# x and out moved by two plain DMAs a chunk, a search built of one-tensor instructions, route weights spread by DMA, and half of norms 3 and 4 centred by VectorE

## The chip, the cores and the metric

The program runs on all eight cores of one Trainium2 chip, and each core works alone on 2 of the 16 images. A core has TensorE (PE, matmuls), VectorE (DVE), ScalarE (ACT), GpSimd (POOL), a queue engine (SyncE, SP) that only issues transfers here, and 16 DMA engines between HBM and the on-chip memory. The metric is the device time of the slowest core, in microseconds (us), lower is better.

## The reference, cut to what matters

Two transformer-like layers over x of shape (16, 64, 56, 56). As the kernel computes it, with a token being one pixel with its 64 channels:

```python
# layer 0: token mixing by a channel scale, then eight experts with a top-2 gate
y = x.mean(axis=(2, 3)); amp = y / norm(y)               # per image
q = ((amp[:, inv] ** 2) @ zmat.T)[:, wires]
x = x + norm1(x) * sigmoid(relu(q) @ W.T)[:, :, None, None]   # norms are over the 64 channels
top2_vals, top2_idx = top_k(softmax(x2 @ gate_w + gate_b), 2)
for e in range(8):
    acc += cw[:, e] * (gelu(x2 @ W1[e] + b1[e]) @ W2[e] + b2[e])
# layer 1: four convolutions with signs as weights, then a routed feed-forward part
conv = concat(bconv 1x5, 1x5 dilated, 5x1, 5x1 dilated)  # 16 output channels each
weights = x4 @ wr + br
idx = top_k(weights, 512 of 1024 ...)                    # here: the 1567 highest of 3136 tokens
out = x + where(chosen, ffn(x4) * weight + x4, x4)       # a token that isn't chosen passes by
```

The setup's shapes (1024 tokens) stand in the small functions; the kernel works on 56 x 56 = 3136 tokens an image, and the chosen ones are those ranked among the first 1567.

## The kernel before, in words

**Tiling.** A core's two images lie on 128 partitions: partition 0 to 63 holds the 64 channels of the upper half of an image, partition 64 to 127 those of the lower half. An image has four chunks, so there are eight chunks k = 0 to 7 (image 0 is chunks 0 to 3). Six chunks are 8 rows of the picture in either half (448 columns, 4 tiles of 112 tokens), chunks 0 and 7 are 4 rows (224 columns, 2 tiles). `X0` (named x_in in the profile) is the input, `X1`, `X2`, `X3` are the sums after each part, `XN2` (norm2) is norm 2 of x, `XH4` norm 4, `FT` the feed-forward result, which lies in `X0`'s memory.

**Stages.** The work is cut into some 860 stages, and the text `STAGES` holds them in one order, written out by hand. Each of the five engines' programs walks that list and issues the stages that are its own, so the text sets the order on every engine; an `@n` names the PSUM bank. Semaphores guard data and banks. The stages of a norm (layer 1 to 4, chunk k) are: `tc` on PE (L699: the chunk turned to token-major and, with the matrix `center`, freed of its mean in one pair of matmuls a tile), `sq` on ACT (L556), `vsum` on DVE (L936), `rstd` on POOL (L501), `mulT` on DVE (L954), `back` on PE (L707) and `evac` or `split` on ACT (L569, L571, L582). For norm 1 `cfold` (L718) sums the four chunks of an image, a short chain on small tiles follows (`cz`, `cvec`, `cpow`, `cs`), and `x1` (L982) forms the first sum. Then `up`, `gelu`, `down`, `mulw`, `acc` (L785, L648, L793, L1059, L511) run for eight experts on each chunk, with the gate's weights spread over the partitions by `cast` DMAs on SP (L481) from a scratch in HBM. The fitting code for a stage `cen` (VectorE takes off the mean) exists but no `cen` stands in `STAGES`.

**The end of layer 1.** `conv` (L809), norm 4, `rlog` (L821: the route weight of all tokens, in rows), then a search for the 1567th highest weight of an image, 8 digits of 4 bits. A digit is `select` on DVE (compares all weights with 16 trial values, L1091), `count` on PE (L837) and `decide` on DVE (L1103, L1105). Image 0 is searched first, then image 1. `hits`, `ranks`, `mask`, `mspread` make the mask, `pick` (L1129) chooses in DVE and frees the bank, and `out` on SP (L486) stores a chunk. The feed-forward part runs beside it: `fup`, `fgelu`, `fdown`, `ffn`; `wspread` on PE (L864) and `wread` on ACT (L663) put a chunk's route weight on all 64 channels, `wmul` (L524) and `wadd` (L531) on POOL multiply and add.

**Transfers of x and out.** One DMA each moves both halves of a chunk. In HBM the access pattern has the two halves as its outermost dimension, then 64 channels, then 448 or 224 neighbouring elements:

```python
step = (true_row(1, k) - true_row(0, k)) * W
return bass.AP(t.tensor, IMAGE[k] * C * PIX + true_row(0, k) * W, ((step, HALVES), (PIX, C), (1, COLS[k])))
```

SP issues x chunk 0 to 3, const_late, x chunk 4 to 7, w_first, w_more, in this order; ACT issues const_early.

## Time and profile before

| | us |
|---|---|
| median of 3 runs | 274.92 (274.35 to 275.3) |
| the profiled execution's own time | 273.94 |
| its span on the slowest core (core 1) | 271.8 |
| spans of the other cores | 268.9 to 270.3 |
| PE busy | 214.1 (79%) |
| DVE, ACT, POOL busy | 158.3, 131.0, 140.3 |
| chain that ended last: PE, DVE, DMA, issue, SP's queue, POOL | 48%, 12%, 9%, 7%, 6%, 5% |

The profile is of one execution, on its slowest core; the span runs from the first to the last instruction, and 2.1 us of the execution's time lie outside it. A busy PE is not PE at its peak. The 40 slices of the span show PE at four tenths for the first five slices, at nine tenths in the middle, and at nothing in the last four, where only the DMA line has digits.

### The profile page before, as it was taken

The numbers are of one execution on the slowest core, as the hardware profiler recorded it, in microseconds if no ns is written. First come the engines' busy times: TensorE is split into PE (matmuls) and PEld (weight loads), VectorE is DVE, ScalarE is ACT, GpSimd is POOL, SyncE is SP. The second block draws the span as 40 slices with busy tenths as digits, with TensorE's granted clock in tenths as the row PEclk, the third lists the DMA queues.
The fourth block names the chain that finished last, engine by engine and source line by source line (L and its number), as shares of the span: only waits on it lengthen the run. The fifth ranks groups of instructions, "written<-read, shape, count | busy, mean of one in ns | idle before, by whom it ended". The sixth has DMA issues, their size and how long they took to land.

```text
span 271.8 us, 4488 instructions; the slowest of 8 cores (268.9 to 271.8 us)
## 1 busy us (share of the span) xinstructions
PE 214.1 (79%) x1438; PEld 118.6 (44%) x1438; DVE 158.3 (58%) x419; ACT 131.0 (48%) x225; POOL 140.3 (52%) x127
## 2 busy tenths in 40 slices
PE   4434488989999699999999999999989998880000
PEld 1324377855543243354445446656555444440000
DVE  1021233699989964566557535777798978870000
ACT  2010132568779364665847556288626853620000
POOL 5133223461577373978848656997737704831000
PEclk9999999999999999999999999999999999886555
DMA  1121150002179419894615122200000000011111
GB/s 38 54 81 51 57 198 2 0 2 56 53 157 232 98 34 226 199 223 87 166 38 136 19 52 68 70 0 2 0 2 0 5 0 1 10 42 46 48 51 42
DMA packets 11782, 17.97 MB, mean 66 GB/s; under 512 B 1136, under 2 KB 11504, under 8 KB 11760
## 3 DMA queue, kind: packets, MB, share of 16 engines
q1 hardware_dynamic: 11616, 17.56, 25.2%
q8 instruction: 12, 0.20, 0.3%
q10 hardware_dynamic: 144, 0.13, 0.2%
q14 instruction: 10, 0.08, 0.1%
HBM read 15.86 MB, written 1.82 MB: 65 GB/s over the span
## 4 chain that ended last, share of the span: by engine, by line
PE 48%; DVE 12%; DMA 9%; issue 7%; SPq 6%; POOL 5%; ACT 2%; POOLq 0%; DVEq 0%; ACTq 0%
PE bank L785 14%; PE bank L793 12%; PE bank L699 8%; DMA x_in<-x 6%; PE bank L707 5%; SPq L462 5%; PE bank L809 2%; POOL x L511 2%; DMA weight_bcast<-cw_scratch 2%; SPq L461 2%; PE bank L853 2%; DVE weighted L1059 1%; POOL x_in L524 1%; PE bank L864 1%; DVE route_tried L1091 1%
## 5 line engine op out<-in xcount | busy, mean ns | idle before, releaser
L511 POOL TENSOR_TENSOR x<-x,weighted 128x448 f32<-128x448 f32 (+1 forms) x64 | 64.4, 1024 | 29.3 <-DVE weighted L1059 28.2
L501 POOL TENSOR_TENSOR rstd<-var_sum,minus_half 112x8 f32<-112x8 f32 (+1 forms) x32 | 47.7, 1496 | 49.8 <-DVE var_sum L936 49.6
L648 ACT ACTIVATE gelu<-bank,w_first 128x896 f32<-128x896 f32 (+1 forms) x64 | 55.6, 913 | 35.3 <-PE bank L785 25.1
L785 PE MATMUL bank<-norm,w_first 64*128 64x448 f32 (+1 forms) x256 | 49.9, 514 | 1.4 <-DVE weighted L1059 0.8
L1059 DVE SCALAR_TENSOR_TENSOR weighted<-bank,w_first,weight_bcast 128x448 f32<-128x448 f32 (+1 forms) x64 | 38.2, 622 | 20.6 <-PE bank L793 10.5
L793 PE MATMUL bank<-gelu,w_more 128*64 128x448 f32 (+1 forms) x256 | 47.5, 502 | 1.7 <-DVE weighted L1059 1.3
L936 DVE TENSOR_REDUCE var_sum<-square 112x8 f32<-112x520 f32 (+1 forms) x32 | 19.8, 624 | 32.2 <-ACT square L556 31.9
L556 ACT ACTIVATE square<-bank 112x512 f32<-112x512 f32 (+1 forms) x32 | 17.1, 544 | 34.1 <-PE bank L699 33.9
L785 PEld LDWEIGHTS bank<-norm,w_first 64*128 64x128 f32 x256 | 22.3, 185 | 24.4 <-issue 23.4
L699 PE MATMUL bank<-const_early,x_in 128*112 128x128 f32 x56 | 14.3, 433 | 19.4 <-DMA x_in<-x 19.4
L793 PEld LDWEIGHTS bank<-gelu,w_more 128*64 128x64 f32 x256 | 16.5, 136 | 28.6 <-issue 27.1
L954 DVE SCALAR_TENSOR_TENSOR norm_tok<-bank,rstd 112x512 f32<-112x512 f32 (+1 forms) x32 | 19.7, 619 | 13.6 <-PE bank L707 9.1
L699 PE MATMUL bank<-const_early,x 128*112 128x128 f32 x168 | 23.3, 288 | 0.5 <-DVE weighted L1059 0.4
L699 PEld LDWEIGHTS bank<-const_early,x 128*112 128x112 f32 x168 | 20.5, 186 | 3.7 <-issue 3.0
L699 PEld LDWEIGHTS bank<-const_early,x_in 128*112 128x112 f32 x56 | 12.1, 303 | 21.9 <-issue 21.9
L707 PE MATMUL bank<-const_early,norm_tok 112*128 112x112 f32 x112 | 18.3, 298 | 0.3 <-DVE x L1064 0.2
L648 ACT ACTIVATE gelu<-bank,w_more 128x896 f32<-128x896 f32 (+1 forms) x16 | 14.3, 912 | 6.8 <-PE bank L785 4.7
L524 POOL TENSOR_TENSOR x_in<-x_in,route_bcast 128x448 f32<-128x448 f32 (+1 forms) x8 | 8.1, 1014 | 18.1 <-ACT route_bcast L663 12.2
L707 PEld LDWEIGHTS bank<-const_early,norm_tok 112*128 112x128 f32 x112 | 13.6, 162 | 6.6 <-issue 5.5
L785 PE MATMUL bank<-norm,w_more 64*128 64x448 f32 (+1 forms) x64 | 14.5, 558 | 0.0
L853 PE MATMUL bank<-gelu,w_more 128*64 128x448 f32 (+1 forms) x64 | 12.9, 526 | 0.0
L809 PE MATMUL bank<-stack,conv_stack 128*32 128x448 f16 (+1 forms) x224 | 11.3, 333 | 0.7 <-DVE stack L962 0.6
(132 smaller groups left out, 235.7 us busy)
## 6 DMA issues: line engine op xcount, KB each, us to landing
weight_bcast<-cw_scratch SPq DMA_DIRECT2D x48, 224.0 KB, 5.0
weight_bcast<-cw_scratch SPq DMA_DIRECT2D x14, 112.0 KB, 3.1
x_in<-x SPq DMA_DIRECT2D x6, 224.0 KB
out<-x SPq DMA_DIRECT2D x6, 224.0 KB
w_more<-more SPq DMA_DIRECT2D x1, 626.5 KB, 8.9
w_first<-weights SPq DMA_DIRECT2D x1, 596.0 KB, 13.3
const_late<-late SPq DMA_DIRECT2D x1, 254.5 KB, 12.8
x_in<-x SPq DMA_DIRECT2D x2, 112.0 KB
```

What stands on the lines that cost most here:

```text
L501: pool.tensor_tensor(tokens(RS, layer, k), tokens(VS, layer, k), HALF_NEG[0:TL, 0:groups(k)], ALU.pow).then_inc(s_rs, 1)
L511: pool.tensor_tensor(chunk(X2, k), chunk(X2 if e else X1, k), TMP[:, slot(TMP_RING, "mulw", k, e), 0:COLS[k]], ALU.add).then_inc(s_acc, 1)
L556: act.activation(SQ[:, n % SQ_RING, 0:groups(k), 1:C + 1], per_token(k, "tc", layer, k), ACT.Square).then_inc(s_sq, 1)
L648: frees(act.activation(G[:, n % G_RING, :, 0:COLS[k]], PS[:, BANK[up]:BANK[up] + 2, 0:COLS[k]], func, bias=bias[:, e:e + 1]), *up)
L699: last = pe.matmul(to, src, col["center"], start=True, stop=True)
L707: last = pe.transpose(bank(*stage)[:, j * TL:(j + 1) * TL], NTK[:, slot(NT_RING, "mulT", layer, k), j * P:(j + 1) * P], ident[0:TL, 0:TL])
L785: last = pe.matmul(PS[:, BANK[stage] + i, 0:COLS[k]], w[h, e, :], chunk(src, k)[h, :], start=True, stop=True)
L793: last = pe.matmul(wide(k, *stage)[C * i:C * i + C, :], W2E[:, e, :], G[:, HIDDEN["gelu", k, e] % G_RING, i, 0:COLS[k]], start=True, stop= ...
L853: last = pe.matmul(wide(k, *stage)[C * i:C * i + C, :], FW2[:, f, :], G[:, HIDDEN["fgelu", k, f] % G_RING, i, 0:COLS[k]], start=f == 0, st ...
L936: dve.tensor_reduce(tokens(VS, layer, k), SQ[:, slot(SQ_RING, "sq", layer, k), 0:groups(k), with_eps], AX.X, ALU.add).then_inc(s_vs, 1)
L954: frees(dve.scalar_tensor_tensor(NTK[:, n % NT_RING, 0:groups(k) * C].rearrange("p (g c) -> p g c", c=C), per_token(k, "tc", layer, k), 8. ...
L1059: frees(dve.scalar_tensor_tensor(TMP[:, n % TMP_RING, 0:COLS[k]], wide(k, "down", k, e), col["b2c"][:, e:e + 1], BCW[:, k % BCW_RING, e, 0 ...
```

## The change

1. **x and out.** `in_dram` now names one half, and each chunk is moved by two DMAs, one for partitions 0 to 63 and one for 64 to 127. Their patterns have 64 channels outermost on both sides. For image 0, SP issues the upper halves and ACT the lower ones, behind const_early; SP issues both for image 1. Who waits for a chunk waits for both.
2. **Search.** What took two tensors (SCALAR_TENSOR_TENSOR, TENSOR_TENSOR on 128 x 1) is now TENSOR_SCALAR with a scalar of each partition. The count of `decide` is added to 2^23, so its bits are read as an integer without the CAST, and constants cancel the mark.
3. **Route weights.** `wspread` and `wread` are gone. After `rlog_read`, SP stores the eight rows of an image to a scratch (`wstore`) and spreads them over 64 partitions a half with four DMAs (`wcast`) into the memory of `XN2`; `wcast` waits for the last `acc` of the image and for the store, and `wmul` waits for `wcast`.
4. **Centring.** `cen 3 0` to `cen 3 3` and `cen 4 0` to `cen 4 3` are in `STAGES`: for image 0 `tc` of norms 3 and 4 is a plain transpose (one instruction a tile where there were two matmuls), and DVE takes off the mean with a reduction and a SCALAR_TENSOR_TENSOR of the bank.
5. **STAGES** is written anew throughout. Table loads of ACT have a column of `WARM` each.

```diff
-        def in_dram(t, k):
-            step = (true_row(1, k) - true_row(0, k)) * W
-            return bass.AP(t.tensor, IMAGE[k] * C * PIX + true_row(0, k) * W, ((step, HALVES), (PIX, C), (1, COLS[k])))
+        def in_dram(t, i, k):
+            return t[IMAGE[k], :, true_row(i, k):true_row(i, k) + ROWS_OF[k], :].rearrange("c h w -> c (h w)")
...
-            for k in range(CHUNKS):
-                if k == QUARTERS:
-                    sp.dma_start(K2[:, :], late).then_inc(s_late, 16)
-                sp.dma_start(chunk(X0, k), in_dram(x, k)).then_inc(s_x[k], 16)
+            for k in range(QUARTERS):
+                sp.dma_start(chunk(X0, k)[HALF[0], :], in_dram(x, 0, k)).then_inc(s_x[k], 16)
+            sp.dma_start(K2[:, :], late).then_inc(s_late, 16)
+            for k in range(QUARTERS, CHUNKS):
+                for i, h in enumerate(HALF):
+                    sp.dma_start(chunk(X0, k)[h, :], in_dram(x, i, k)).then_inc(s_x[k], 16)
...
+                elif name == "wstore":
+                    im, = piece
+                    done(sp, "rlog", im, 0)
+                    done(sp, "rlog", im, 1)
+                    sp.dma_start(route_out[im], WR[0:P:TRIES, im, :]).then_inc(s_route[im], 16)
+                elif name == "wcast":
+                    im, = piece
+                    mine = range(QUARTERS * im, QUARTERS * im + QUARTERS)
+                    sp.wait_ge(s_acc, max(place("acc", k, E - 1) for k in mine) + 1)
+                    sp.wait_ge(s_route[im], 16)
+                    for i, h in enumerate(HALF):
+                        big, small = BIG[im], SMALL[im]
+                        rows = route_out[im].rearrange("(n i) t -> i n t", i=HALVES)[i]
+                        sp.dma_start(WB[h, AT_COL[big[0]]:AT_COL[big[-1]] + T].rearrange("p (n t) -> p n t", t=T),
+                                     rows[0:len(big)].unsqueeze(0).to_broadcast([C, len(big), T])).then_inc(s_wide[im], 16)
+                        sp.dma_start(chunk(WB, small)[h, :], rows[len(big):QUARTERS, 0:COLS[small]].to_broadcast([C, COLS[small]])).then_inc(
...
-                    sp.dma_start(in_dram(out, k), chunk(X3, k)).then_inc(s_out[k], 16)
+                    for i, h in enumerate(HALF):
+                        sp.dma_start(in_dram(out, i, k), chunk(X3, k)[h, :]).then_inc(s_out[k], 16)
...
-                    done(pool, "wspread", k)
-                    pool.tensor_tensor(chunk(FT, k), chunk(FT, k), WB[:, slot(WB_RING, "wread", k), 0:COLS[k]],
-                                       ALU.mult).then_inc(s_wmul, 1)
+                    pool.wait_ge(s_wide[IMAGE[k]], 2 * HALVES * 16)
+                    pool.tensor_tensor(chunk(FT, k), chunk(FT, k), chunk(WB, k), ALU.mult).then_inc(s_wmul, 1)
...
             act.dma_start(K1[:, :], early).then_inc(s_early, 16)
+            for k in range(QUARTERS):
+                act.dma_start(chunk(X0, k)[HALF[1], :], in_dram(x, 1, k)).then_inc(s_x[k], 16)
...
-                        link(dve.scalar_tensor_tensor(own[:, 3:4], digit, DIGITS[d - 1], own[:, 1:2], ALU.logical_shift_left,
-                                                      ALU.bitwise_xor))
+                        link(dve.tensor_scalar(asked, found, DIGITS[d - 1], later, SHL, XOR))
...
-                    link(dve.tensor_copy(digit, own[:, 2:3].bitcast(F32)))
...
-tc 1 0 @0; sq 1 0; vsum 1 0; rstd 1 0; tc 1 1 @1; tc 1 2 @2; tc 1 3 @3; tc 1 4 @4; sq 1 1; vsum 1 1; sq 1 2; vsum 1 2; sq 1
+tc 1 0 @0; sq 1 0; vsum 1 0; rstd 1 0; tc 1 1 @1; tc 1 2 @2; tc 1 3 @3; sq 1 1; vsum 1 1; sq 1 2; tc 1 4 @4; mulT 1 0; vsum
```

**SP's queue, whole, but for the middle.** Before, from the start of the program, and then from the last `cast` to the end (x_in is `X0`; const_late, w_first and w_more are tables):

```order
L462 DMA x_in<-x 128x1x224
L462 DMA x_in<-x 128x1x448 x3
L461 DMA const_late<-late 128x509
L462 DMA x_in<-x 128x1x448 x3
L462 DMA x_in<-x 128x1x224
L463 DMA w_first<-weights 128x1192
...
L486 DMA out<-x 2x64x224
L486 DMA out<-x 2x64x448 x6
L486 DMA out<-x 2x64x224
```

Now the same two places:

```order
L477 DMA x_in<-x 64x224
L477 DMA x_in<-x 64x448 x3
L478 DMA const_late<-late 128x509
L481 DMA x_in<-x 64x448 x6
L481 DMA x_in<-x 64x224 x2
L482 DMA w_first<-weights 128x1192
...
L506 DMA route_scratch<-route_rows 8x448
L515 DMA norm<-route_scratch 64x3x448
L517 DMA norm<-route_scratch 64x224
...
L523 DMA out<-x 64x448 x10
L523 DMA out<-x 64x224 x2
```

The chunks have become halves of 64 rows, and the route weights' five DMAs an image stand between the last `cast` and the stores of out.

**PE, norm 1.** Before, from the warm-up matmuls to `cfold 0` (bank is PSUM; norm_tok is what `mulT` wrote):

```order
L672 MATMUL bank<-idle_work 128x448 x8
L699 MATMUL bank<-const_early,x_in 112x128 x26
L707 MATMUL bank<-const_early,norm_tok 128x112 x10
L699 MATMUL bank<-const_early,x_in 112x128 x2
L707 MATMUL bank<-const_early,norm_tok 128x112 x4
L718 MATMUL bank<-sums,const_late 128x1 x4
```

Now:

```order
L701 MATMUL bank<-idle_work 128x448 x8
L728 MATMUL bank<-const_early,x_in 112x128 x18
L736 MATMUL bank<-const_early,norm_tok 128x112 x2
L728 MATMUL bank<-const_early,x_in 112x128 x4
L736 MATMUL bank<-const_early,norm_tok 128x112 x8
L728 MATMUL bank<-const_early,x_in 112x128 x2
L736 MATMUL bank<-const_early,norm_tok 128x112 x4
L728 MATMUL bank<-const_early,x_in 112x128 x4
L747 MATMUL bank<-sums,const_late 128x1 x4
```

The first `back` came behind chunks 5 and 6 of the input and now comes behind chunk 4; all eight `tc` still stand ahead of `cfold 0`.

**DVE, one digit of the second search.** Before, a digit without other work between (route_tried is the compare of all weights):

```order
L1103 TENSOR_SCALAR select_enough,select_base<-bank 128x16
L1105 CAST select_digit<-select_base 128x1
L1089 SCALAR_TENSOR_TENSOR select_base<-select_digit,select_base 128x1
L1091 TENSOR_SCALAR route_tried,select_count<-route_rows,select_base 128x448
L1094 SCALAR_TENSOR_TENSOR select_base<-select_digit,select_base 128x1
L1097 TENSOR_TENSOR select_base<-select_base,select_steps 128x1
```

Now:

```order
L1122 TENSOR_SCALAR select_enough,select_base<-bank 128x16
L1108 TENSOR_SCALAR select_base<-select_base 128x1
L1109 TENSOR_SCALAR route_tried,select_count<-route_rows,select_base 128x448
L1114 TENSOR_SCALAR select_base<-select_base 128x1
L1116 TENSOR_SCALAR select_base<-select_base,select_steps 128x1
```

One instruction fewer stands between the count and the next compare, and the two behind the compare read one tensor each.

## Rows read from the trace of the kernel before

**Rows 1.** Stretches, core 1: PE, PEld, DVE, ACT, POOL busy; PEclk, DMA share, GB/s.

```profile
0.00:41.30 41.30, 19.91 (x79) 15.74 (x79) 9.19 (x24) 7.70 (x17) 13.66 (x12) 1.00 0.23 79
41.30:60.00 18.70, 17.31 (x102) 13.52 (x102) 11.88 (x41) 8.89 (x26) 9.22 (x8) 1.00 0.00 1
60.00:230.00 170.00, 164.82 (x1156) 82.51 (x1156) 124.78 (x317) 107.86 (x165) 108.29 (x99) 1.00 0.33 77
230.00:246.30 16.30, 12.09 (x108) 6.87 (x104) 12.45 (x39) 6.53 (x18) 9.16 (x9) 0.89 0.08 26
246.30:271.80 25.50, 0.00 (x0) 0.00 (x0) 0.00 (x0) 0.00 (x0) 0.00 (x0) 0.50 0.13 47
```

**Rows 2.** Timeline, start: start us, us, engine line operation [idle before <-releaser].

```profile
1.24 3.17 PE L672 MATMUL bank<-idle_work 128*128 128x448 f16 x8 [1.24 <-DVEq L901]
...
7.10 1.16 PE L699 MATMUL bank<-const_early,x_in 128*112 128x128 f32 x4 [2.69 <-DMA x_in<-x]
...
11.66 2.02 PE L699 MATMUL bank<-const_early,x_in 128*112 128x128 f32 x8 [3.40 <-DMA x_in<-x]
...
13.72 0.60 ACT L556 ACTIVATE square<-bank 112x512 f32<-112x512 f32 x1 [5.04 <-PE bank L699]
14.35 0.69 DVE L936 TENSOR_REDUCE var_sum<-square 112x8 f32<-112x520 f32 x1 [5.21 <-ACT square L556]
15.12 1.65 POOL L501 TENSOR_TENSOR rstd<-var_sum,minus_half 112x8 f32<-112x8 f32 x1 [4.82 <-DVE var_sum L936]
...
35.04 2.02 PE L699 MATMUL bank<-const_early,x_in 128*112 128x128 f32 x8 [2.63 <-DMA x_in<-x]
...
41.29 1.84 PE L718 MATMUL bank<-sums,const_late 128*128 128x1 f32 x8 [0.77 <-issue]
```

**Rows 3.** DMA issues: out<-in, issuing queue, count, KB each, median us to landing.

```profile
weight_bcast<-cw_scratch SPq DMA_DIRECT2D x48, 224.0 KB, 5.0
...
out<-x SPq DMA_DIRECT2D x6, 224.0 KB
...
cw_scratch<-cw_rows SPq DMA_DIRECT2D x1, 112.0 KB, 2.2
```

**Rows 4.** Table by stretch, core 1, while `cast` DMAs run.

```profile
80.00:84.00 4.00, 4.00 (x26) 1.58 (x22) 3.79 (x10) 3.79 (x5) 1.21 (x1) 1.00 1.07 232
```

**Rows 5.** Instructions that write weight_bcast, SP's queue: ns to issue, min/median/max.

```profile
L481 SPq DMA_DIRECT2D weight_bcast<-cw_scratch x62: 573/590/1245, 64.1 to 172.1; - x62
```

**Rows 6.** Timeline, end: the stores of out and the last `pick`.

```profile
235.22 25.77 SPq L486 DMA_DIRECT2D out<-x  x8
...
245.86 0.41 DVE L1129 COPY_PREDICATED x<-bank,x_in 128x224 f32<-128x224 int32 x1 [1.17 <-POOL x_in L531]
```

**Rows 7.** Table by stretch, core 3, norm 1: its granted clock.

```profile
8.00:36.00 28.00, 11.21 (x45) 9.78 (x46) 4.46 (x8) 2.99 (x5) 7.57 (x5) 0.51 0.29 96
```

**Rows 8.** The chain that ended last: start us, us, what.

```profile
59.57 0.53 PE bank L707 x4
...
118.15 0.88 PE bank L699 x8
...
222.01 1.65 PE bank L864 x8
```

**Rows 9.** Timeline of the second search: first compare, one digit, last digit.

```profile
217.41 0.68 DVE L1091 TENSOR_SCALAR_CACHE_REDUCE route_tried<-route_rows,select_base 128x448 f32<-128x448 f32 x1
...
225.67 1.05 DVE L1097 TENSOR_TENSOR select_base<-select_base,select_steps 128x1 int32<-128x1 int32 x1
...
228.37 0.68 DVE L1091 TENSOR_SCALAR_CACHE_REDUCE route_tried<-route_rows,select_base 128x448 f32<-128x448 f32 x1
...
229.91 0.15 DVE L1105 CAST select_digit<-select_base 128x1 int32<-128x1 f32 x1
230.30 0.68 DVE L1091 TENSOR_SCALAR_CACHE_REDUCE route_tried<-route_rows,select_base 128x448 f32<-128x448 f32 x1
...
238.43 0.16 DVE L1107 SCALAR_TENSOR_TENSOR select_base<-select_digit,select_base 128x1 int32<-128x1 int32 x1
```

More of the change, by code:

```diff
@@ new lines @@
+count 0 2 @3; low 3 7; vsum 4 4; wstore 0; resid 2; fgelu 1 1; wcast 0; wmul 0; fdown 2 @6; rstd 4 4; ffn 2; decide 0 2;
+select 0 3; conv 5 @2; wadd 0; conv 6 @3; conv 7 @1; wmul 2; conv_read 5; count 0 3 @2; conv_read 6; tc 4 6 @3; sq 4 6; tc 4
+5 @6; mulT 4 4; conv_read 7; decide 0 3; vsum 4 6; fup 3 0 @1; rstd 4 6; select 0 4; fup 1 0 @4; count 0 4 @0; sq 4 5; vsum
+4 5; fgelu 3 0; back 4 4 @7; decide 0 4; select 0 5; columns 0 @1; tc 4 7 @2; mulT 4 6; fdown 3 @0; columns_read 0; rstd 4
+5; count 0 5 @3; fgelu 1 0; back 4 6 @1; sq 4 7; mulT 4 5; decide 0 5; vsum 4 7; back 4 5 @6; evac 4 5; select 0 6; wadd 2;
@@ new lines @@
+fdown 1 @3; count 0 6 @6; evac 4 6; rstd 4 7; mulT 4 7; evac 4 4; back 4 7 @7; ffn 1; wmul 1; rlog 1 0 @2; wadd 1; resid 6;
+evac 4 7; rlog 1 1 @7; decide 0 6; rlog_read 1 0; rlog_read 1 1; wstore 1; select 0 7; count 0 7 @3; fup 5 1 @5; decide 0 7;
+wcast 1; fup 6 1 @2; select 1 0; resid 3; hits 0; fgelu 5 1; count 1 0 @7; decide 1 0; select 1 1; fup 5 0 @4; ranks 0 @1;
+resid 7; count 1 1 @7; ffn 3; decide 1 1; fgelu 5 0; fup 6 0 @6; select 1 2; count 1 2 @0; decide 1 2; fgelu 6 0; select 1
+3; fdown 5 @4; count 1 3 @0; mask 0; ffn 5; fup 4 1 @5; fgelu 6 1; decide 1 3; wmul 3; mspread 0 @4; select 1 4; columns 1
@@ L198 @@
+7; pick 7; out 7
 """
```

232 lines of the change are left out of this document (109 added, 123 removed).

## The prediction

> **What bounds the kernel now.** The first view to read is the table by stretches [rows 1]. Three different kernels stand in it. From 60 to 230 us PE is busy for 164.8 of 170 us at a granted clock of 1.00: this stretch is PE's, and only PE work taken away shortens it. Up to 41.3 us PE is busy for 19.9 us and the other engines for less, while the DMA share is 0.23. From 246.3 us on no engine computes for 25.5 us, and DMA runs at a share of 0.13, 47 GB/s.
>
> The second view is the timeline of the start [rows 2]: each `tc` of norm 1 ends an idle time of PE whose releaser is the DMA of x. Chunk 1 is taken up at 11.66 and chunk 6 at 35.04, five chunks later: 4.7 us for each 224 KB, with const_late between, some 50 GB/s. The third is the timeline of the end [rows 6]: SP starts storing at 235.22, the last `pick` ends at 246.27, and the span ends at 271.8. The stores take 36.6 us for 1.6 MB, 4.5 us for each full chunk, wherever compute stands.
>
> A share of 0.13 of 16 engines is two engines, and 47 GB/s are then 23.5 GB/s each. The `cast` DMAs, 64 partitions on the outside, fill all 16 (share 1.07, 232 GB/s) [rows 4]. What sets x and out apart in the code is the dimension of two halves on the outside. So the two ends are bound by a shape, not by bytes.
>
> **1a. Loads of x.** New halves have the pattern of 64 rows that the `cast` and the scratch store have; the store of 64 rows by 448 lands in 2.2 us [rows 3]. Image 0 with const_early and const_late is about 1.2 MB, 5 us at 232 GB/s. The first chunk is two issues (0.59 us each [rows 5], on two queues) and 2.2 us: in at 3.5 to 4 us, while PE is in its warm-up matmuls until 4.41 [rows 2]. No later chunk is waited for. What is late next is norm 1 itself: four chunks of image 0 up to `cfold 0`. POOL is its slowest engine with 1.65 us a chunk [rows 2]: `tc 1 0` from 4.4, `sq` 0.4, `vsum` 0.4, first `rstd` at about 6.2 to 7.2; chunk 1 arrives there at 9 (its `tc` at 2.02 us, `sq` 0.60, `vsum` 0.69), and three `rstd` in a row end at about 14; then `mulT` 0.7, `back` 0.5, `evac` some 0.7: 16.2. If PE stays at the low level of 1.2 GHz, its eight `tc` (7 chunks' worth at 2.02) and four `back` come to 17.4 us behind 4.4, 21.8. Core 3 shows a granted clock of 0.51, the low level, over norm 1, but PE was busy for only 11.2 of those 28 us [rows 7]; now it runs without a gap behind the warm-up. At the high level a full `tc` is 0.88 us [rows 8]. I take 17.5, near the warm end, against 41.29 [rows 2]: **23.8 us** gained, bounds 19.5 and 25. The later order up to 60 us does the same work in nearly the same order; PE is busy there for 17.3 of 18.7 us, so if more of it fell on the high level up to 4 us more could go, and I count none. The weights' 1.2 MB come behind x at 8.4 us of issuing and are in by about 17, as `gcen` is reached; 2 us of wait here is the other bound.
>
> **1b. Stores of out.** Of 16 stores, eight (chunks 6, 5, 4, 7) come behind the last `mask`. A full `pick` is some 0.65 us (0.41 for 224 columns [rows 6]), an issue 0.55 to 0.59, two an `out`, so SP's issuing is what ends last: eight issues from the first of those picks are 4.6 us, the landing 2.2, and 1.7 us of that lie beside the other picks. The tail behind the last `pick` becomes 5 us instead of 25.5: **20.5 us** gained, bounds 18.5 (landing as slow as the 5.0 of a `cast`) and 22.
>
> **2. Search.** From the first compare of image 1 at 217.41 to the end of its last digit at 238.6 are 21.2 us [rows 9], 2.6 a digit. The undisturbed digit is 1.93 us (228.37 to 230.30). It loses the CAST, 0.15 and its link, 0.19 in all: 1.74, eight times 13.9, and two small operations more at digit 1: 14.3 is the floor, 21.2 the ceiling. The two-tensor operations behind the compare took up to 1.05 us instead of 0.16 when POOL had work in progress [rows 9], which made decide wait; with one tensor I expect 0.15 each time. PE still has a `fup` or `fdown` between two counts. I take 16.5: **4.7 us**. Behind the search, `ranks` no longer stands behind `fdown 6`; 7.7 us from there to the last `pick` become 6: **1.7 us** (0 to 2.5). Image 0's search gives DVE back some 4.5 us in a stretch where DVE isn't last; I count it as what pays for 4.
>
> **3. Route weights.** On PE `wspread` is 0.83 us a full chunk (two in 1.65 us [rows 8]). Three of eight stand ahead of the second search, in PE's own stretch: **2.1 us**. The others lie beside the search and are counted there. What is added: rows read, store 2.2 us, four issues 2.4 us, landing. An image is 0.8 MB of writes, 3.5 us at 232 GB/s, and a `cast` lands in 5.0 us [rows 3]: 10 to 12 us from the rows to `wmul`. SP holds nothing else then but the stores of out, 9 us later in the order. On POOL, however, `rstd 4 4`, `4 6`, `4 5`, `4 7` queue behind `wmul 0`. In PE's order some 9.5 us of matmuls stand between `rlog 0` and `tc 4 4`, and 18 us from there to `rlog 1`, while POOL needs 9.5 us from `wmul 0` to `rstd 4 7`. So I cost it at nothing, and a cover of about 5 us is what hides it; each us beyond delays the second search by one.
>
> **4. Centring.** A full chunk's `tc` is eight instructions in 0.88 us; a transpose of four is 0.53 [rows 8]. Seven chunks' worth (two norms, 14 tiles each) at 0.35: **2.5 us** off PE. DVE pays a reduction and a pass of the bank, nearest row `vsum` at 0.69 [rows 2], 1.4 us a chunk, 9.7 us in all. DVE is busy for 124.8 of 170 us in the middle [rows 1], so there is room on the average; if there were none, the bound is 9.7 us lost.
>
> **Sum**, against the profiled execution: 271.8 - 23.8 - 2.1 - 2.5 - 4.7 - 1.7 - 20.5 = 216.5 us of span. Outside the span lie 2.1 us: 218.6. The median of the runs is 1.0 above the profiled execution, which I carry half: **219 us**.
>
> **A rule that speaks against 1.** The rows show two engines for the old pattern and 16 for one with 64 outside [rows 1, 4]. The Trainium skill, "DMA: Bandwidth & Descriptors", Rules for kernel authors, says that two transfers to disjoint halves of the partitions serialize, since both spray over all 16 engines, and advises one transfer of 128 partitions. By that rule alone this change gives nothing at the ends, the third rival's 264. The same table says that an outermost dimension of c below 16 confines a DMA to c engines. By that rule the old DMAs ran on two, and the trace agrees with a share of 0.13; the first rule speaks of transfers that fill 16 already.
>
> **Rivals.**
> - *The middle gives nothing back.* Centring lands where DVE is last, or `wmul 0` holds the four `rstd` on POOL past their cover. For it: DVE is at 73% in the middle, and norm chains of image 0 get longer by 1.4 us a chunk. Against: 4.5 us of search leave DVE. Price: the 4.6 us of 3 and 4, and up to 6 more: 224 to 230, say 228.
> - *Norm 1 is better than counted.* PE at the high level through 41 to 60 as well, search at its floor: 6 us less, 213.
> - *The halves don't spread, so the change doesn't do what it says.* Loads stay at 4.7 us a chunk, compute ends 11 us earlier only (2.1 + 2.5 + 4.7 + 1.7), the stores start at 224 and take 36.6 us: 261 of span, 264. Against it: the store and `cast` rows of 64 partitions [rows 3, 4].
> - *Slower: PE's clock.* The middle holds some 160 us of PE work. If the waits that DVE's centring puts between matmuls made the chip grant the low level there, as it does on core 3 in norm 1 at 40% busy, the work would double, and 219 would become 379. It decides from a mean granted clock of 0.74 on: 160 / 0.74 - 160 = 56, all that is gained. Against: 1.00 at 97% busy [rows 1], and the change makes PE denser.
>
> **How the numbers follow.** Forecast, 214 to 224: 0.64. Middle gives nothing: 0.18. Better than counted: 0.12. Halves don't spread: 0.04. Clock: 0.01; others, 0.01, slower or the same by half. The range takes the forecast's bounds (norm 1 cold +4, stores +2, search +3; -6 below), and the second case: **211 to 231**. Faster by over 0.3% 0.98, the same within 0.3% (about what a measurement of this kernel can tell) 0.005, slower 0.015.
>
> **What would show it.** Right: the first `cfold` starts at 16 to 18; DMA share well over 0.13 in the first 15 us; PE waits for no x behind 5 us; 5 us between the last `pick` and the end; a digit at 1.75; PE over 95% busy in the middle. Wrong: PE idle with a releaser in DVE's centring or in POOL's `rstd` behind a wait for the route cast; `tc` at 2 us a chunk all through norm 1; a granted clock under 0.9 in the middle; out's stores still at 4 us a chunk, which alone would make the time 236 and more.

## The result and the profile after

| | before | after |
|---|---|---|
| median of the runs, timed beside each other, us | 275.11 (274.35 to 275.41) | 220.49 (220.15 to 221.29) |
| profiled execution, us | 273.9 | 220.15 |
| its span, us | 271.8 | 218.4 |
| PE busy, us | 214.1 | 198.3 |

The numbers after are of three executions; a fourth, 244.23 us, had the cores of one die at a lower clock and some 20 us longer, and executions like it are left out of all medians and ratios here. The ratio of the times is 0.8023, with a 95% interval of 0.799 to 0.8057. The forecast was 219 us, in a range of 211 to 231, with 216.5 us of span. The sum holds to 2 us; its terms don't all hold as well, so part of that closeness is luck.

First the table by stretches of the kernel after, core 1; columns as in [rows 1], to which these rows answer:

```profile
0.00:17.00 17.00, 13.10 (x78) 10.65 (x78) 7.68 (x22) 6.99 (x17) 11.69 (x11) 1.00 0.72 191
17.00:32.00 15.00, 13.53 (x84) 10.34 (x83) 11.44 (x32) 7.68 (x22) 9.17 (x8) 0.77 0.01 2
...
140.00:180.00 40.00, 39.77 (x358) 22.54 (x356) 33.53 (x82) 24.96 (x47) 28.44 (x24) 1.00 0.14 33
180.00:200.00 20.00, 18.34 (x94) 8.66 (x92) 14.18 (x59) 10.21 (x16) 12.43 (x13) 0.83 0.17 43
200.00:214.00 14.00, 9.44 (x100) 5.36 (x99) 10.37 (x37) 4.50 (x15) 7.64 (x8) 1.00 0.32 76
214.00:219.00 5.00, 0.00 (x0) 0.00 (x0) 0.00 (x0) 0.00 (x0) 0.00 (x0) 0.58 0.45 112
```

At the start DMA runs at a share of 0.72 and 191 GB/s instead of 0.23 and 79. The stretch without compute at the end is 6.5 us long instead of 25.5. Two rows show the granted clock below 1.00 while PE is at work: 17 to 32 us, and 180 to 200 us. The second one matters below.

The timeline of the start, which answers to [rows 2], and then how long its `tc` matmuls ran before and after 9.9 us (ns, min/median/max, first and last start):

```profile
5.73 6.22 PE L728 MATMUL bank<-const_early,x_in 128*112 128x128 f32 x36 [1.32 <-DMA x_in<-x]
...
7.92 1.02 POOL L538 TENSOR_TENSOR rstd<-var_sum,minus_half 112x4 f32<-112x4 f32 x1 [3.68 <-DVE var_sum L951]
...
10.04 8.04 POOL L538 TENSOR_TENSOR rstd<-var_sum,minus_half 112x8 f32<-112x8 f32 x5 [1.10 <-DVE var_sum L951]
...
14.35 0.96 PE L736 MATMUL bank<-const_early,norm_tok 112*128 112x112 f32 x8 [1.34 <-DVE norm_tok L969]
...
17.10 1.02 PE L747 MATMUL bank<-sums,const_late 128*128 128x1 f32 x8
```

```profile
L728 PE MATMUL bank<-const_early,x_in x18: 421/421/527, 5.7 to 9.5; 128*112 128x128 f32 x18
...
L728 PE MATMUL bank<-const_early,x_in x25: 272/273/313, 9.9 to 12.7; 128*112 128x128 f32 x25
```

PE waits once for x, 1.32 us, and then takes chunks 0 to 4 up in one piece, 36 instructions in 6.22 us. About half of them run as at the low level, although the row for 0 to 17 us gives the clock as 1.00: up to 9.9 us a `tc` matmul takes 421 ns and starts 0.21 us behind the one before, just as from 23 to 25 us, where the granted clock is 0.50; from then on it takes 273 ns and they start every 0.11 us. POOL then runs five `rstd` without a gap: it is the slowest engine of norm 1, as the prediction had it. `cfold 0` starts at 17.10.

DMA issues of the kernel after, columns as in [rows 3]:

```profile
out<-x SPq DMA_DIRECT2D x12, 112.0 KB, 2.3
x_in<-x SPq DMA_DIRECT2D x9, 112.0 KB, 4.6
...
x_in<-x ACTq DMA_DIRECT2D x3, 112.0 KB, 4.4
...
x_in<-x ACTq DMA_DIRECT2D x1, 56.0 KB, 4.4
```

And the timeline of the second search and the end, which answers to [rows 6, 9]; the last line has the 16 issues of out by themselves (ns, min/median/max):

```profile
186.76 0.68 DVE L1109 TENSOR_SCALAR_CACHE_REDUCE route_tried<-route_rows,select_steps 128x448 f32<-128x448 f32 x1 [0.16 <-ACT route_rows L625]
...
198.51 0.68 DVE L1109 TENSOR_SCALAR_CACHE_REDUCE route_tried<-route_rows,select_base 128x448 f32<-128x448 f32 x1
...
200.48 0.68 DVE L1109 TENSOR_SCALAR_CACHE_REDUCE route_tried<-route_rows,select_base 128x448 f32<-128x448 f32 x1
...
205.89 0.21 DVE L1125 TENSOR_SCALAR select_base<-select_base 128x1 int32<-128x1 int32 x1
...
204.06 12.38 SPq L523 DMA_DIRECT2D out<-x  x16
...
209.65 2.24 DVE L1146 COPY_PREDICATED x<-bank,x_in 128x448 f32<-128x448 int32 x4 [0.64 <-PE bank L892]
...
L523 SPq DMA_DIRECT2D out<-x x16: 466/582/1474, 204.1 to 215.9; - x16
```

The search runs from 186.76 to 206.1, 19.3 us. SP issues the 16 stores from 204.06 to 216.44. One issue is 0.58 us and the next starts 0.62 us behind it, but SP pauses for picks between the first eight. The last eight fill 210.59 to 216.44 without a pause; the first of them takes 1.47 us. The last pick ends at 211.89. With a landing of 2.0 us for the last one (a short chunk) that is the end of the span, 218.4.

The five stretches of the sum, predicted and measured (us; the last column adds up to 271.8 - 218.4 = 53.4, but for rounding):

| stretch | predicted | after | gain predicted | gain measured |
|---|---|---|---|---|
| to the first `cfold 0` | 41.3 to 17.5 | 17.1 | 23.8 | 24.2 |
| to the first compare of the second search | 2.1 + 2.5 less | 169.7 long, 176.1 before | 4.6 | 6.5 |
| second search | 21.2 to 16.5 | 19.3 | 4.7 | 1.9 |
| to the last pick | 7.7 to 6 | 5.8 | 1.7 | 1.9 |
| tail | 25.5 to 5 | 6.5 | 20.5 | 19.0 |

### The profile page after: what moved, and what is told of

It is laid out like the page before. It is cut to its first block, busy times and chain, and to the rows that moved or that the text cites. A ratio compares the mean times of both kernels' runs of the same rounds, so it can differ in the third digit from the quotient of the medians.

```text
span 218.4 us, 4372 instructions; the slowest of 8 cores (213.5 to 218.4 us)
## 1 busy us (share of the span) xinstructions
PE 198.3 (91%) x1378; PEld 106.9 (49%) x1378; DVE 160.5 (74%) x416; ACT 127.1 (58%) x217; POOL 140.4 (64%) x127
## 4 chain that ended last, share of the span: by engine, by line
PE 63%; DMA 13%; DVE 10%; SPq 4%; issue 3%; ACT 2%; POOL 1%; ACTq 0%; DVEq 0%
PE bank L814 17%; PE bank L822 13%; DMA weight_bcast<-cw_scratch 8%; PE bank L728 8%; PE bank L882 6%; PE bank L736 5%; PE bank L838 5%; SPq L500 4%; DMA cw_scratch<-cw_rows 3%; PE bank L866 2%; DMA x_in<-x 2%; DVE weighted L1074 2%; PE bank L726 2%; PE bank L850 1%; DVE norm_tok L969 1%
## 5 line engine op out<-in xcount | busy, mean ns | idle before, releaser
L548 POOL TENSOR_TENSOR x<-x,weighted 128x448 f32<-128x448 f32 (+1 forms) x64 | 65.0, 1030 | 28.5 <-DVE weighted L1074 26.1
L686 ACT ACTIVATE gelu<-bank,w_first 128x896 f32<-128x896 f32 (+1 forms) x64 | 56.3, 912 | 25.3 <-PE bank L814 17.1
L814 PE MATMUL bank<-norm,w_first 64*128 64x448 f32 (+1 forms) x256 | 50.5, 515 | 1.3 <-DVE weighted L1074 1.1
L1074 DVE SCALAR_TENSOR_TENSOR weighted<-bank,w_first,weight_bcast 128x448 f32<-128x448 f32 (+1 forms) x64 | 38.2, 621 | 17.5 <-PE bank L822 10.3
L822 PE MATMUL bank<-gelu,w_more 128*64 128x448 f32 (+1 forms) x256 | 47.6, 502 | 2.6 <-DVE weighted L1074 2.6
L736 PE MATMUL bank<-const_early,norm_tok 112*128 112x112 f32 x112 | 16.3, 272 | 1.7 <-DVE norm_tok L969 1.7
L728 PE MATMUL bank<-const_early,x 128*112 128x128 f32 x112 | 17.1, 301 | 0.2
L728 PEld LDWEIGHTS bank<-const_early,x 128*112 128x112 f32 x112 | 14.8, 197 | 3.3 <-issue 1.7
L561 POOL TENSOR_TENSOR x_in<-x_in,norm 128x448 f32<-128x448 f32 (+1 forms) x8 | 8.1, 1016 | 12.6 <-ACT x_in L692 10.2
L736 PEld LDWEIGHTS bank<-const_early,norm_tok 112*128 112x128 f32 x112 | 12.3, 149 | 5.8 <-DVE norm_tok L969 2.4
L882 PE MATMUL bank<-gelu,w_more 128*64 128x448 f32 (+1 forms) x64 | 13.8, 557 | 0.0
L609 ACT ACTIVATE norm<-bank 128x448 f32<-128x448 f32 (+1 forms) x16 | 7.5, 491 | 7.9 <-PE bank L736 7.9
L838 PE MATMUL bank<-stack,conv_stack 128*32 128x448 f16 (+1 forms) x224 | 11.2, 333 | 0.0
L728 PE MATMUL bank<-const_early,x_in 128*112 128x128 f32 x56 | 8.9, 326 | 1.3 <-DMA x_in<-x 1.3
```

Source lines behind the costliest of these rows:

```text
L548: pool.tensor_tensor(chunk(X2, k), chunk(X2 if e else X1, k), TMP[:, slot(TMP_RING, "mulw", k, e), 0:COLS[k]], ALU.add).then_inc(s_acc, 1)
L686: frees(act.activation(G[:, n % G_RING, :, 0:COLS[k]], PS[:, BANK[up]:BANK[up] + 2, 0:COLS[k]], func, bias=bias[:, e:e + 1]), *up)
L728: last = pe.matmul(to, src, col["center"], start=True, stop=True)
L736: last = pe.transpose(bank(*stage)[:, j * TL:(j + 1) * TL], NTK[:, slot(NT_RING, "mulT", layer, k), j * P:(j + 1) * P], ident[0:TL, 0:TL])
L814: last = pe.matmul(PS[:, BANK[stage] + i, 0:COLS[k]], w[h, e, :], chunk(src, k)[h, :], start=True, stop=True)
L822: last = pe.matmul(wide(k, *stage)[C * i:C * i + C, :], W2E[:, e, :], G[:, HIDDEN["gelu", k, e] % G_RING, i, 0:COLS[k]], start=True, stop= ...
```

## The experiments

Twelve kernels ran. Differences of time to the changed kernel are taken from the ratios to the kernel before, times 275.1 us.

### Loads of x as before

```
-            for k in range(QUARTERS):
-                sp.dma_start(chunk(X0, k)[HALF[0], :], in_dram(x, 0, k))...
...
+            for k in range(CHUNKS):
...
+                sp.dma_start(chunk(X0, k), pair_dram(x, k)).then_inc(s_x[k], 16)
```

(`pair_dram` is the pattern of before: the two halves outermost, 64 rows inside. All eight loads are on SP again, with const_late in the middle.)

> The changed kernel, with x loaded again by one DMA a chunk, the two halves outermost; all else as changed. Theory (the outermost dimension of two confines a load to two engines): chunks come every 4.7 us again, chunks 6 and 7 stand ahead of cfold 0 in PE's order, so cfold 0 is back at about 41 us instead of 17.1 and the time is 221 + 24 = 245 us, DMA share about 0.13 in the first 35 us. Rival (the rewritten order makes the front short, not the loads): cfold 0 at 25 to 30 us, time about 232 us.

Measured 246.4 us, one run: +25. Its first `cfold` starts at 41.2 us. The table by stretches of this kernel (core 4):

```profile
17.00:32.00 15.00, 7.23 (x32) 6.33 (x31) 3.88 (x6) 2.13 (x5) 4.91 (x3) 0.50 0.13 51
```

Share 0.13 and 51 GB/s are back, and with them a PE at half load at the low level. The gain at the front is the loads', not the order's.

### Stores of out as before

```
-                    for i, h in enumerate(HALF):
-                        sp.dma_start(in_dram(out, i, k), chunk(X3, k)[h, :])...
+                    sp.dma_start(pair_dram(out, k), chunk(X3, k)).then_inc(s_out[k], 16)
```

> The changed kernel, with out stored again by one DMA a chunk, the two halves outermost; all else as changed. Theory: eight stores take 36.6 us from the first issue at about 204 us, so the span ends at about 241 to 243 instead of 218.4: time 243 to 245 us, DMA share 0.13 behind 205 us. Rival (the tail was long because it started late, as part of a queue behind picks): time 221 to 228 us.

Measured 244.5 us: +24. The last pick ends at 213.95, the span at 242.7. This kernel's tail (core 2):

```profile
216.00:240.00 24.00, 0.00 (x0) 0.00 (x0) 0.00 (x0) 0.00 (x0) 0.00 (x0) 0.52 0.13 49
```

From the first issue at 206.12 to the end are 36.6 us, as before the change, though they start 29 us earlier: the stores' length doesn't depend on when they start.

### Two DMAs a chunk, halves outermost in each

```
         def in_dram(t, i, k):
+            step = (true_row(1, k) - true_row(0, k)) * W
+            return bass.AP(t.tensor, IMAGE[k] * C * PIX + true_row(0, k) * W + COLS[k] // 2 * i,
+                           ((step, HALVES), (PIX, C), (1, COLS[k] // 2)))
```

(the SBUF side is the same half of the chunk's columns, on all 128 partitions)

> The changed kernel, x and out with two DMAs a chunk as now, but each DMA is half of the columns of all 128 partitions, so that the two halves are outermost in each again. Same number of DMAs, same bytes, same queues. Theory (the outermost dimension decides): both ends as before the change, 221 + 24 + 23 = 268 us, share 0.13 at the ends. Rival (more and smaller DMAs in flight do it): 221 us, within 3. Between the two (each DMA is on two engines, but not on the same two): share 0.25, 235 to 245 us.

Measured 274.4 us, one run: all of the ends' gain is gone. Two rows of this kernel's table (core 2), start and tail:

```profile
17.00:32.00 15.00, 6.43 (x26) 5.53 (x26) 4.68 (x8) 2.13 (x5) 6.11 (x4) 0.50 0.14 48
...
242.00:268.00 26.00, 0.00 (x0) 0.00 (x0) 0.00 (x0) 0.00 (x0) 0.00 (x0) 0.53 0.14 44
```

Number of DMAs, bytes and queues are those of the changed kernel; what differs is the outermost dimension, and with it rows of half the length. Half the length alone can't be it, since the two kernels above had the full length and the same share of 0.13. So the outermost dimension decides, not that there are two DMAs. The Trainium skill, "DMA: Bandwidth & Descriptors", Rules for kernel authors, advises against two transfers to disjoint halves of the partitions; no run here shows its own case, a transfer that fills 16 engines. Here the one transfer had two outermost, and splitting it is worth 45 us (measured by itself in the next run). The run is 6 us slower than expected: rows of half the length run at 44 GB/s instead of 49, and `cfold 0` starts at 43.3.

### The kernel before, with the new loads and stores alone

The diff is the x and out part of the change, on the kernel before, with its own order.

> The kernel before, with its own order, search, route weights and centring, and only x and out as two plain DMAs a chunk. Theory (the ends are worth what the prediction gave them, in any order): 275.1 - 23.8 - 20.5 = 231 us, within 3. Rival (part of the gain at the front comes from the new order): 234 to 240 us. Rival (the middle also gains from weights that come earlier): under 228 us.

Measured 229.9 us, ratio 0.8342 (0.8292 to 0.8392): -45.6 us, 44.3 predicted for 1a and 1b. Rivals on the order and on the weights miss by 4 and 2 us. The start of this kernel (core 2) answers to the first row of the table above:

```profile
0.00:17.00 17.00, 13.51 (x73) 11.05 (x74) 6.79 (x21) 6.51 (x14) 10.95 (x10) 1.00 0.79 189
```

### One-tensor search code added to that kernel

```
-                        link(dve.scalar_tensor_tensor(own[:, 3:4], digit, DIGITS[d - 1], own[:, 1:2], ...))
+                        link(dve.tensor_scalar(asked, found, DIGITS[d - 1], later, SHL, XOR))
...
-                    link(dve.tensor_copy(digit, own[:, 2:3].bitcast(F32)))
```

> The kernel before with x and out as two plain DMAs a chunk (229.9 us) and now also the one-tensor search code, in the order of before. The prediction's term for the code, 4.7 us, was worked out in this order: 225 us. Rival (the code is worth 12 us, as it was when taken out of the changed kernel): 218 us. Rival (in the old order most of it is hidden by PE's work between two counts): 228 us or more.

Measured 224.7 us, ratio 0.8187 (0.8153 to 0.822): 4.3 us by the ratios, 5.2 by the medians, 4.7 predicted. The number agrees, the place does not. First compare of search 0, first compare of search 1 and last operation of search 1, first of the kernel above (core 2), then of this one (core 6):

```profile
170.47 0.68 DVE L1096 TENSOR_SCALAR_CACHE_REDUCE route_tried<-route_rows,select_base 128x448 f32<-128x448 f32 x1
...
195.98 0.68 DVE L1096 TENSOR_SCALAR_CACHE_REDUCE route_tried<-route_rows,select_base 128x448 f32<-128x448 f32 x1
...
216.60 0.16 DVE L1112 SCALAR_TENSOR_TENSOR select_base<-select_digit,select_base 128x1 int32<-128x1 int32 x1
```

```profile
168.85 0.68 DVE L1108 TENSOR_SCALAR_CACHE_REDUCE route_tried<-route_rows,select_steps 128x448 f32<-128x448 f32 x1
...
192.76 0.68 DVE L1108 TENSOR_SCALAR_CACHE_REDUCE route_tried<-route_rows,select_steps 128x448 f32<-128x448 f32 x1 [0.24 <-DVE select_base L1113]
...
211.16 0.21 DVE L1124 TENSOR_SCALAR select_base<-select_base 128x1 int32<-128x1 int32 x1
```

The second search fell from 20.8 to 18.6 us, 2.2, and not by 4.7. The stretch ahead of it fell from 25.5 to 23.9, 1.6 us which the prediction had counted at nothing. The other cores show the same two steps within 0.2 us. What is left to the changed kernel, 4.5 us by the ratios, is what route weights, centring and the rewritten order are worth together.

### The old search code in the changed kernel

> The changed kernel with the search code of before (CAST, two-tensor operations behind the compare), in the new order. By the prediction's term the new code is worth 4.7 us in the second search alone: 225.6 us. By what the profile after shows (the second search took 19.3 us, 21.2 before): +1.9, 222.8 us. Rival (PE's fup and fdown between two counts set the digit, so the code of VectorE doesn't matter): within 1 us of 220.9.

Measured 232.6 us, ratio 0.8453 (0.8423 to 0.8484): +11.8 us. None of the three theories: the same code is worth 4 to 5 us in the old order and 12 in the new one. By DVE's timeline the stretch from the first compare of search 0 to that of search 1 grew from 26.1 to 32.0 us, and the second search from 19.3 to 23.1. Instructions by line, this kernel, then the changed one (ns, min/median/max):

```profile
L1117 DVE TENSOR_TENSOR select_base<-select_base,select_steps x12: 159/159/1052, 167.7 to 213.3; 128x1 int32<-128x1 int32 x12
...
L1109 DVE SCALAR_TENSOR_TENSOR select_base<-select_digit,select_base x12: 149/160/1149, 169.9 to 214.5; 128x1 int32<-128x1 int32 x12
```

```profile
L1116 DVE TENSOR_SCALAR select_base<-select_base,select_steps x12: 213/214/215, 165.3 to 203.1; 128x1 int32<-128x1 int32 x12
```

An operation on one element a partition takes 0.16 us with two tensors, and now and then over 1 us; with one tensor and a scalar of each partition it takes 0.21, every time. The long ones stand beside POOL (old search code, core 0):

```profile
176.63 1.05 DVE L1117 TENSOR_TENSOR select_base<-select_base,select_steps 128x1 int32<-128x1 int32 x1
```

```profile
176.54 1.13 POOL L561 TENSOR_TENSOR x_in<-x_in,norm 128x448 f32<-128x448 f32 x1
```

The DVE operation ends at 177.68, POOL's at 177.67. Between the two first compares eleven of these operations run long, 6.4 us beyond 0.16 each, and that stretch grew by 5.9; in the second search nine do, 4.8 us beyond, and it grew by 3.7. In the kernel before, in its own order, the same sums are 3.3 and 3.2 us. So the new order puts more of the two-tensor operations beside POOL's work. The Trainium skill, "GPSIMD Engine Reference", 1. Specifications, says that POOL's SBUF interface is shared with DVE's instructions that have two SBUF inputs; the rows agree. Who waits then is PE, in this kernel's waits of 160 to 190 us:

```profile
PE bank L866 <- DVE norm_tok L974: 1.9, 2, 1.2
```

PE was busy for 23.1 of the 27 us from 160 on, 26.8 in the changed kernel. In the new order, conv, `tc 4` and `count` of image 0 stand close behind each other on PE; that their waits on DVE carry the delay on to the rest is read from the waits, no run takes them apart.

### Without the centring on VectorE

The `cen` stages are taken out of the order, and the centring matmul comes back with them.

> The changed kernel without its centring stages: norms 3 and 4 of image 0 are again centred by PE's matmul, in the new order. Theory of the prediction (PE sets the middle, centring on VectorE is worth 2.5 us): 220.9 + 2.5 = 223.4 us, PE busy 2.5 us more. Rival (VectorE is last at some of these places, its 9.7 us cost part of it): 219 to 221 us. Rival (the new order leans on it): over 225 us.

Measured 222.8 us, ratio 0.8099 (0.8067 to 0.8131): +2.1 us by the ratios. From the first `cfold` to the first compare of the second search the median core takes 171.2 us here and 168.7 in the changed kernel, 2.5 us. Busy times on its page:

```profile
PE 202.4 (92%) x1406; PEld 112.0 (51%) x1406; DVE 153.3 (69%) x400; ACT 127.0 (57%) x217; POOL 140.7 (64%) x127
```

In the changed kernel DVE is busy for 160.5 - 153.3 = 7.2 us more with the 16 centring instructions, where 9.7 had been counted. Since the whole 2.5 us counted for PE came out, DVE's part is hidden. PE's busy time of 202.4 can't be set against the 2.5 counted: in this execution the granted clock was 0.55 from 17 to 32 us, 0.77 in the changed kernel's.

### Route weights later

```
+                    for again in range(2):
+                        if again:
+                            sp.wait_ge(s_wide[im], 2 * HALVES * 16)
                         for i, h in enumerate(HALF):
                             ...
-                    pool.wait_ge(s_wide[IMAGE[k]], 2 * HALVES * 16)
+                    pool.wait_ge(s_wide[IMAGE[k]], 2 * 2 * HALVES * 16)
```

> The changed kernel with the route casts sent twice, the second time behind the landing of the first: wmul of either image may start some 6.5 us later. The prediction holds that the route cast costs nothing and that a cover of 5 us hides it, each us beyond delaying the second search by one; wmul 0 already waited for 2.5 us in the profile after. Theory: the cover of 5 us is partly used, so 6.5 us more delay the chain rstd 4 4 - tc 4 6 - second search by 2 to 5 us: 223 to 226 us. Rival (cover larger than 9 us): 221 us, within 1. Rival (all of it lands on the path): 227.5 us or more.

Measured 228.3 us, ratio 0.8293 (0.8254 to 0.8333): +7.4 us. The timeline of POOL, first of the changed kernel, then of this one:

```profile
168.92 0.66 POOL L561 TENSOR_TENSOR x_in<-x_in,norm 128x224 f32<-128x224 f32 x1 [2.45 <-DMA norm<-route_scratch]
171.32 1.65 POOL L538 TENSOR_TENSOR rstd<-var_sum,minus_half 112x8 f32<-112x8 f32 x1 [1.75 <-DVE var_sum L951]
```

```profile
178.85 0.65 POOL L564 TENSOR_TENSOR x_in<-x_in,norm 128x224 f32<-128x224 f32 x1 [11.03 <-DMA norm<-route_scratch]
179.47 1.65 POOL L541 TENSOR_TENSOR rstd<-var_sum,minus_half 112x8 f32<-112x8 f32 x1
```

In the changed kernel `wmul 0` already holds POOL for 2.45 us, and `rstd 4 4` behind it still waits for DVE for 1.75. So POOL has 4.2 us there in which its next work isn't ready, the cast uses 2.45 of them, and 1.75 is the cover that is left, where about 5 us had been taken. Here (core 5) the wait grew by 8.6 us, 1.75 of it covered, 6.8 not. The waits of this kernel from 160 to 190 us name the chain, and the row by stretch its clock:

```profile
DVE norm_tok L972 <- POOL rstd L541: 5.7, 1, 5.7
PE bank L817 <- DVE select_enough L1125: 4.9, 1, 4.9
```

```profile
177.00:190.00 13.00, 8.15 (x40) 4.62 (x39) 6.39 (x20) 3.76 (x13) 8.35 (x7) 0.74 0.01 3
```

The first compare of the second search comes at 195.21 instead of 186.76. Of these 8.5 us 1.35 are there ahead of the first search, so 7.1 are the cast's, for 6.8 us beyond the cover. But the clock is part of that price: it fell to a mean of 0.74 behind PE's wait. On cores 2 and 3 of this kernel it stayed at the high level between the searches, and there 4.9 and 5.0 us beyond the cover delayed the second search by 3.0 and 3.1; on the six cores where it fell, 4.6 to 6.8 us became 4.3 to 7.1. The rest of the 7.4 us lies behind the second search: from its end to the last pick are 7.2 to 9.0 us on these cores, 5.8 to 6.8 in the changed kernel.

### More PE work in the second search

```
+                    if k >= QUARTERS:
+                        done(pe, "fup", k, 0)
+                        for i in range(HALVES):
+                            pe.matmul(wide(k, *stage)[C * i:C * i + C, :], FW2[:, 0, :], G[...], start=True, stop=True)
```

> The changed kernel with the first half of fdown done twice for the chunks of image 1: four instructions more a full chunk, 0.86 us each at the high level, 3.0 us in all (three full chunks and a short one), nearly all inside the second search, about as much as wspread had. Theory PE (fup and fdown between two counts set the digit): +2.5 to +3.5 us, 223.5 to 224.5. Theory VectorE (its chain of compare, count, decide sets the digit, PE's work is hidden): under +1 us.

Measured 226.1 us, ratio 0.8203 (0.8167 to 0.8238): +5.0 us for 3.0 us of matmuls. PE's work isn't hidden behind the search. Core by core, among cores whose clock is low for as long, the second search grew by 2.3 to 2.4 us, from 18.1 to 20.4 or from 19.4 to 21.8. The stretch from there to the last pick, where the last `fdown` stands, grew by 2.6; in it the clock falls once more on all eight cores, in the changed kernel on one. The tail shrank by 1.2. So the excess lies behind the search; how much of it is the clock's isn't shown.

### The last stores' lower halves on ACT

```
+OUT_BY_ACT = (3, 6, 5, 4, 7)
-                        sp.dma_start(in_dram(out, i, k), chunk(X3, k)[h, :]).then_inc(s_out[k], 16)
+                        if not (i and k in OUT_BY_ACT):
+                            sp.dma_start(in_dram(out, i, k), chunk(X3, k)[h, :]).then_inc(s_out[k], 16)
+                elif name == "out" and piece[0] in OUT_BY_ACT:
+                    k, = piece
+                    done(act, "mspread", k)
+                    act.dma_start(in_dram(out, 1, k), chunk(X3, k)[HALF[1], :]).then_inc(s_out[k], 16)
```

> The changed kernel with the lower halves of the last five stores of out (chunks 3, 6, 5, 4, 7) issued by ACT, which has no other work by then; 11 issues stay on SP. Theory (the tail of 6.5 us is SP's issuing, 16 issues in 12.4 us): the last issue comes within 1 us of the last pick, the tail becomes 3.5 us, 220.9 - 3 = 218 us. Rival (the landing sets the tail, or ACT's issue is slow beside SP's): 220 to 221 us.

Measured 218.2 us, ratio 0.796 (0.7931 to 0.7989): -1.7 us by the ratios, -2.3 by the medians. The end of its timeline (core 6):

```profile
203.53 10.04 SPq L525 DMA_DIRECT2D out<-x  x11
...
208.94 4.92 ACTq L601 DMA_DIRECT2D out<-x  x5
209.12 2.25 DVE L1153 COPY_PREDICATED x<-bank,x_in 128x448 f32<-128x448 int32 x4 [0.65 <-PE bank L899]
```

The last pick ends at 211.37, the last issue at 213.9, the span at 216.2: a tail of 4.8 us, 6.5 in the changed kernel. With five of the issues on another queue the tail is shorter, so SP's issuing had been the bound. The tail was expected at 3.5, and over the eight cores it is 3.4 to 4.8. On core 6 an issue is 0.60 us on SP and 0.70 on ACT by the median, but the first behind the last mask takes 1.83 us on both queues at once; no run says why. (The expectation reads 12.4 us of issuing for 16; 5.85 of them, for the last eight, bound the tail.)

### Unused matmuls ahead of the first counts

```
                     turn(*stage)
+                    for _ in range(3 if im == 1 and d < 3 else 0):
+                        pe.matmul(bank(*stage)[:, 0:T], IDLE[:, 0:P], IDLE[:, :], start=True, stop=True)
                     pe.wait_ge(s_cnt[im], d + 1)
```

> The changed kernel with three unused matmuls on PE (f16, 448 columns, zeros) ahead of each of the first three counts of the second search, where PE is idle for 0.7 and 0.5 us before its clock falls to the low level. Theory (the idle time lets the clock fall, and the low level costs the search 2 to 2.5 us on up and down matmuls): clock at the high level through the search, 220.9 - 2 = 219 us. Rival (the clock falls anyway, or it costs nothing since VectorE sets the digit): within 0.7 us of 220.9, or slower by the matmuls' own 0.6 us a digit.

Measured 219.5 us, ratio 0.7989 (0.7958 to 0.802): too near to 0.8023 to tell by the time alone. The traces tell. The row for 190 to 198 us, first of the changed kernel, then of this one (core 5):

```profile
190.00:198.00 8.00, 6.80 (x23) 2.87 (x22) 4.40 (x21) 1.68 (x3) 3.18 (x3) 0.57 0.42 102
```

```profile
190.00:198.00 8.00, 7.44 (x41) 3.57 (x39) 6.52 (x32) 3.35 (x5) 5.02 (x6) 1.00 0.39 102
```

And PE's timeline, the same matmuls, again changed kernel first:

```profile
191.01 0.58 PE L866 MATMUL bank<-const_late,select_count 128*128 128x16 f32 x2 [0.74 <-DVE route_tried L1109]
192.05 1.86 PE L814 MATMUL bank<-norm,w_more 64*128 64x448 f32 x4 [0.46 <-DVE select_enough L1122]
...
194.38 3.26 PE L882 MATMUL bank<-gelu,w_more 128*64 128x448 f32 x8
```

```profile
193.47 1.02 PE L814 MATMUL bank<-norm,w_more 64*128 64x448 f32 x4 [0.46 <-DVE select_enough L1124]
...
195.23 1.72 PE L884 MATMUL bank<-gelu,w_more 128*64 128x448 f32 x8
```

Without the fill PE idles 0.74 and 0.46 us between its short instructions, and its clock is then at the low level (1.2 GHz) for the next `fup` and the next `fdown`: 1.86 + 3.26 instead of 1.02 + 1.72, 2.4 us more. With it the search runs from 188.47 to 205.37, 16.9 us instead of 19.3. All cores agree: in the changed kernel the clock is low for part of the second search on each of the eight (19.4 us on five, 18.1 on three), and in this kernel and the next one on none of sixteen (16.9 us).

The idle moments alone don't decide it, however. In the kernel with the loads of before, which has this search unchanged, core 6 has the same two waits of 0.74 and 0.46 us, and its clock stays up:

```profile
217.40:225.40 8.00, 6.80 (x41) 3.37 (x42) 6.50 (x32) 3.81 (x5) 4.80 (x5) 1.00 0.37 102
```

Its search takes 16.4 us, from 214.17 to 230.67, without a fill, and core 4 of the kernel with two DMAs and the halves outermost agrees (16.4). So the low level costs up to 3 us here, and the fill itself half a us.

### Both of these

> Both of the two kernels above in one. If both theories hold 216 us; if only the stores do 218 us.

Measured 216.4 us, ratio 0.7873 (0.7854 to 0.7893): -4.1 us against the changed kernel. Against the kernel with ACT's stores alone, timed beside it, the fill is worth 2.4 us by the ratios and 1.8 by the medians, and the intervals stand apart. The second search takes 16.9 us, the tail 3.9. This is the fastest version here.

## Why the prediction was right, and where it was not

**1a, loads.** Right, 24.2 for 23.8, and for the reason given. The kernel without this part is 25 us slower, and the outermost dimension alone does it. A step that missed is the arrival of the first chunk, "in at 3.5 to 4 us ... No later chunk is waited for": ACT's half of it, 56 KB, lands 4.4 us behind its issue, with the other loads under way, not in the 2.2 us of a lone scratch store, and PE waits 1.3 us for it, up to 5.73. PE then stays at the low level up to 9.9 us, so half of its cold case came true (the bound on that side was 19.5). Neither shows in the sum: POOL's first `rstd` starts 1.7 us later than was reckoned, 7.92 for 6.2, and the 17.5 us had been taken with 1.3 us above the chain of 16.2.

**1b, stores.** Of the mechanism each part is right: 36.6 us when put back, issues that bound the tail afterwards. The term is too large by 1.5 us. The price of an issue, 0.55 to 0.59, holds (0.58). But eight of them take 5.85 us and not 4.6, since each starts 0.62 behind the last and the first takes 1.47, and 1.3 us of them lie beside the other picks, not 1.7; the landing is 2.0 for 2.2.

**2, the search.** The step that failed is the term for the second search, 16.5 us and 4.7 gained: it took 19.3, and gained 1.9. What was missing in it is PE's clock, which falls to the low level at digit 1: 2.4 us by the two matmul groups, up to 3 by the cores where it stayed up. There the search takes 16.4 us, and a digit without other work 1.80 instead of 1.74: a one-tensor operation with a scalar of each partition is 0.21 us, the 0.15 was that of one with constants alone. The prediction had the clock as a rival for the middle, where it stayed at 1.00, and not here, where PE has gaps. The code's own part was mis-sized too: in the old order it is worth 2.2 us in this search, so about as much again must come from the new order and from the route weights gone from PE, which the prediction counts in the same term and no run takes apart.

**The 4.5 us of the first search**, "in a stretch where DVE isn't last; I count it as what pays for 4": wrong in both orders. In the old one the stretch shortens by 1.6 us, which with 2.2 in the second search makes up most of the 4.3 measured; that the prediction's 4.7 lies so near is luck. In the new one the old code costs 5.9 us of that stretch and 11.8 in all.

**3, route weights.** "I cost it at nothing" holds, but by 1.75 us and not by 5: the cast arrives 2.45 us late for POOL. "Each us beyond delays the second search by one" holds only with the clock's fall in it; where the clock stayed up a us cost 0.6.

**4, centring.** 2.5 predicted, 2.1 to 2.5 measured. The rival that the middle gives nothing back is out: the middle gained 6.5 us, 2 more than counted, so the sum came out right with search and tail short by 2.8 and 1.5, which is luck. What these 2 us are isn't shown by a run of their own; the first search's 1.6 us in the old order is a candidate, and the new order has PE at 99% between 100 and 180 us.

**The rival on the halves** is out by its own measure: stores land in 2.3 us and DMA runs at 191 GB/s at the start.

## What to carry to other kernels

When a DMA runs at a share of about 2/16, look at its outermost dimension first: two plain DMAs with 64 rows outside were worth 45 us of 275 here, as an edit that touches nothing else. Price a piece of code in the order in which it will run; the same search code was worth 4 to 5 us in one order and 12 in another, and the time that its two-tensor operations lose beside POOL, 6.5 us in one and 11.2 in the other, goes the same way. And once a stretch alternates between engines, count with PE's clock as well as its work: it fell there on nearly every core and cost up to 3 us, and nine unused matmuls kept it up. When a sum agrees, look at its terms by stretch: the search term agreed with its run to 0.4 us and had two errors in it.
